# Fills, set-up order and placement of v centring and masked q in an mLSTM cross-attention and mixture-of-experts kernel

**Trace summary.** The page is one execution under the profiler, slowest core; times in us unless marked ns, Lnnn a source line. Parts: engine busy times, 40 slices in busy tenths (PEclk is TensorE's granted clock), DMA queues, the critical chain, the costliest instruction groups (busy, mean ns, idle before and its releaser), DMA issues.

```text
span 164.4 us, 2689 instructions
## 1 busy us (share of the span) xinstructions
PE 151.9 (92%) x948; PEld 110.6 (67%) x948; DVE 120.2 (73%) x266; ACT 95.5 (58%) x131; POOL 35.3 (21%) x44
## 2 busy tenths in 40 slices
PE   7999699999899899889999899899899899999970
PEld 2457367676648667567888688688688688688850
DVE  1699965586888767965494975966957958958781
ACT  4063242243355788993868577677777768768600
POOL 7860003803044100000610500501402304100000
PEclk9999999999999999999999999999999999999995
DMA  4993000440000000000698340030220000000006
GB/s 130 225 215 119 2 0 4 125 134 0 0 2 6 0 0 0 0 4 8 225 472 371 84 124 4 30 97 0 65 63 0 0 0 0 0 0 0 4 2 128
DMA packets 11541, 10.86 MB, mean 66 GB/s; under 512 B 1749, under 2 KB 10242, under 8 KB 11274
## 3 DMA queue, kind: packets, MB, share of 16 engines
q1 hardware_dynamic: 10474, 10.19, 21.2%
q10 hardware_dynamic: 1056, 0.52, 1.2%
HBM read 10.15 MB, written 0.56 MB: 65 GB/s over the span
## 4 chain that ended last, share of the span: by engine, by line
PE 51%; DVE 26%; ACT 10%; issue 7%; DMA 3%; DVEq 1%; SPq 0%; ACTq 0%
DVE h_lo L860 10%; PE ps L1259 6%; PE ps L1261 5%; PE ps L1260 5%; PE ps L1087 5%; PE ps L999 4%; ACT h_hi L516 4%; PE ps L1182 4%; PE ps L1183 4%; PE ps L1184 4%; DMA comb_all<-in_x 3%; DVE part_all L912 2%; PE ps L1070 2%; ACT h_f L512 2%; PE ps L1148 2%
## 5 line engine op out<-in xcount | busy, mean ns | idle before, releaser
L860 DVE TENSOR_TENSOR h_lo<-h_f,h_hi 128x1024 fp32r<-128x1024 f32 x30 | 43.3, 1446 | 14.0 <-ACT h_hi L516 14.0
L512 ACT ACTIVATE h_f<-ps,b_now 128x1024 f32<-128x1024 f32 x30 | 33.6, 1120 | 22.7 <-PE ps L1184 17.4
L362 POOL TENSOR_TENSOR w_lo<-raw,w_hi 128x1024 fp32r<-128x1024 f32 x8 | 20.2, 2522 | 88.0 <-DVE w_hi L685 88.0
L516 ACT ACTIVATE h_hi<-ps,b_now 128x1024 fp32r<-128x1024 f32 x30 | 33.3, 1111 | 0.0
L1259 PE MATMUL ps<-h_hi,w_hi 128*128 128x512 f32 x64 | 26.1, 408 | 1.9 <-DVE h_lo L860 1.9
L1182 PE MATMUL ps<-n_hi,w_hi 128*128 128x512 f32 x64 | 25.5, 399 | 1.4 <-ACT h_hi L516 1.4
L1261 PE MATMUL ps<-h_lo,w_hi 128*128 128x512 f32 x64 | 25.3, 396 | 0.0
L1183 PE MATMUL ps<-n_hi,w_lo 128*128 128x512 f32 x64 | 25.2, 394 | 0.0
L1260 PE MATMUL ps<-h_hi,w_lo 128*128 128x512 f32 x64 | 25.2, 394 | 0.0
L1184 PE MATMUL ps<-n_lo,w_hi 128*128 128x512 f32 x64 | 24.9, 390 | 0.0
L1259 PEld LDWEIGHTS ps<-h_hi,w_hi 128*128 128x128 f32 x64 | 12.0, 188 | 6.9 <-DVE h_lo L860 4.1
(11 more groups left out here) (188 smaller groups left out, 201.3 us busy)
## 6 DMA issues: line engine op xcount, KB each, us to landing
raw<-in_L_ffn_w SPq DMA_DIRECT2D x16, 256.0 KB, 3.1
comb_all<-comb_dram SPq DMA_DIRECT2D x1, 3072.0 KB, 11.7
comb_all<-comb_dram SPq DMA_DIRECT2D x1, 1024.0 KB, 4.8
comb_all<-in_ctx ACTq DMA_DIRECT2D x2, 256.0 KB, 5.0
comb_all<-in_x SPq DMA_DIRECT2D x2, 256.0 KB, 4.3
x<-in_x SPq DMA_DIRECT2D x2, 256.0 KB, 5.6
out<-y SPq DMA_DIRECT2D x4, 128.0 KB, 2.5
onw<-n_L_xattn_outnorm_weight SPq DMA_DIRECT2D x1, 64.0 KB, 3.9
```

The source lines that it names most:

```text
L362: pool.tensor_tensor(w_lo[:, slot, :], raw[:, slot, :], w_hi[:, slot, :].bitcast(F32), ALU.subtract).then_inc(s["p_wlo"], 1)
L512: act.activation(h_f[:, g % 2, :], src, ACT.Silu, bias=bias)
L516: act.activation(h_hi[:, g % 4, :], src, ACT.Silu, bias=bias).then_inc(s["a_hi"], 1)
L860: dve.tensor_tensor(h_lo[:, g % 4, :], h_f[:, g % 2, :], h_hi[:, g % 4, :].bitcast(F32), ALU.subtract).then_inc(s["v_lo"], 1)
```

**Starting point.**

| what | value |
|---|---|
| median of 3 runs | 166.49 us (166.38 to 167.08) |
| the profiled execution: its time, its span | 166.42 us, 164.4 us |
| PE busy | 151.9 us (92%), 948 matmuls |
| DVE busy | 120.2 us (73%) |
| ACT busy | 95.5 us (58%) |
| POOL busy | 35.3 us (21%) |
| chain that ended last | PE 51%, DVE 26%, ACT 10%, issue 7%, DMA 3% |

**Reference program.**

```python
q, k, v = layernorm(x), ctx, ctx
gate_i, gate_f = concat(q, k, v) @ w_i + b_i, concat(q, k, v) @ w_f + b_f
cs = cumsum(log_sigmoid(gate_f))
log_D = where(lower_triangle, cs[s] - cs[t] + gate_i[t], -inf);  m = max(log_D)
C = (q @ k.T) / sqrt(16) * exp(log_D - m)
h = (C / (max(abs(sum(C)), exp(-m)) + 1e-6)) @ v
x = x + per_head_norm(h) * weight
n = layer_norm(layernorm(x));  x2 = x + n + n @ mix_w + mix_b
n2 = layer_norm(x2);  p = softmax(n2 @ router_w);  keep the 2 largest p
out = x2 + sum_e p[e] * (silu(n2 @ w1[e] + b1[e]) @ w2[e] + b2[e])
```

**Change tried.** VectorE fills pick and v2 during its first microseconds, and GpSimd runs its two selections on pick ahead of the other masks. ScalarE's first reciprocal-square-root guess comes after the first copy of c_t; VectorE makes six of the eight qn tiles instead of five, and wc before them. The centring of v is divided: rows 0 to 63 where it was, rows 64 to 127 after the gate chain. The eight masking operations of q are spread over four places. a_hi is made on ScalarE, a_lo later on VectorE. On TensorE the gate product of ctx comes ahead of the transposes of q, and the dummy matmuls are fewer.

```diff
--- before.py
+++ after.py
@@ -36,7 +36,7 @@
...
-QN_BY_ACT = 5
+QN_BY_DVE = 6
 T_BANK, Z_BANK = (2, 7), (3, 3, 4, 5)
@@ -47,7 +47,7 @@
-FILL_WARM, FILL_Q, FILL_GATES, FILL_A, FILL_SUMS, FILL_HEADS, FILL_NORMS, FILL_Z, FILL_ROUTE, FILL_UP = 30, 5, 7, 3, 4, 19, 1, 1, 4, 3
+FILL_WARM, FILL_C, FILL_Q, FILL_GATES, FILL_HEADS, FILL_NORMS, FILL_Z, FILL_ROUTE, FILL_UP = 18, 2, 3, 5, 19, 1, 1, 4, 3
...
...
@@ -306,13 +306,20 @@
...
-            for t in (tri, pick, e8, head_of_row):
+            for t in (tri, e8, head_of_row):
                 k.mark(pool.memset(t[:], 1.0))
             k.mark(pool.memset(later_bf[:], 0.0))
...
             pool.tensor_tensor(eye2[:], ident[:, 0:S], ident[:, S:128], ALU.add).then_inc(s["c_small"], 1)
+
+            pool.wait_ge(s["c_zero"], 2)
+            v = pick[:]
+            k.then(pool.affine_select(out=v, in_=v, compare_op=ALU.is_ge, fill=0.0, base=0,
+                                      pattern=[[-NH, NT], [-64, 2], [0, S]], channel_multiplier=1))
+            pool.affine_select(out=v, in_=v, compare_op=ALU.is_ge, fill=0.0, base=NH - 1,
+                               pattern=[[NH, NT], [64, 2], [0, S]], channel_multiplier=-1).then_inc(s["c_pick"], 1)
             k.then(pool.affine_select(out=tri[:], in_=tri[:], compare_op=ALU.is_ge, fill=0.0, base=0,
...
@@ -337,17 +344,8 @@
...
-            v = pick[:]
-            k.then(pool.affine_select(out=v, in_=v, compare_op=ALU.is_ge, fill=0.0, base=0,
-                                      pattern=[[-NH, NT], [-64, 2], [0, S]], channel_multiplier=1))
-            pool.affine_select(out=v, in_=v, compare_op=ALU.is_ge, fill=0.0, base=NH - 1,
-                               pattern=[[NH, NT], [64, 2], [0, S]], channel_multiplier=-1).then_inc(s["c_pick"], 1)
-
-            pool.memset(v2[:], 0.0).then_inc(s["c_v2zero"], 1)
-            pool.wait_ge(s["c_v2zero"], 1)
             for b in range(2):
                 pool.memset(v2[64 * b:64 * b + 64, :, :, b, DH:DH + 1], 1.0).then_inc(s["c_v2zero"], 1)
-                pool.wait_ge(s["c_v2zero"], b + 2)
             def first_norm(half):
@@ -399,15 +397,15 @@
...
-            rsqrt_guess(0, 1, NT)
-
             for a in range(2):
                 act.wait_ge(s["t_ctx"], 4 * (a + 1))
...
                                ACT.Copy).then_inc(s["a_ct"], 1)
+                if a == 0:
+                    rsqrt_guess(0, 1, NT)
             act.wait_ge(s["v_mr0"], 1)
-            for j in range(QN_BY_ACT, NT):
+            for j in range(QN_BY_DVE, NT):
                 act.activation(qn[:, j], x1[:, j], ACT.Identity, bias=mr0[:, j:j + 1], scale=rstd[:, j:j + 1]
                                ).then_inc(s["a_qn"], 1)
@@ -420,6 +418,10 @@
...
             act.activation(lnf[:], ef[:], ACT.Ln, bias=1.0).then_inc(s["a_ln"], 1)
+            for b in range(2):
+                rows = slice(64 * b, 64 * b + 64)
+                act.wait_ge(s["v_a"], b + 1)
+                act.activation(a_hi[rows, :], a_blk[rows, b], ACT.Copy).then_inc(s["a_ahi"], 1)
             act.wait_ge(s["t_cs"], 1)
             act.wait_ge(s["v_a"], 2)
...
@@ -551,6 +553,8 @@
...
             dve.memset(c_blk[:], 0.0).then_inc(s["c_blkzero"], 1)
+            dve.memset(pick[:], 1.0).then_inc(s["c_zero"], 1)
+            dve.memset(v2[:], 0.0).then_inc(s["c_zero"], 1)
             for j in range(NT):
...
@@ -586,13 +590,13 @@
...
                                      op1=ALU.mult).then_inc(s["v_mr0"], 1)
-            for j in range(QN_BY_ACT):
+            dve.wait_ge(s["ld_gate"], 64)
+            dve.tensor_tensor(wc[:], wg[:, 1], wg[:, 2], ALU.add).then_inc(s["v_wc"], 1)
+
+            for j in range(QN_BY_DVE):
                 dve.tensor_scalar(qn[:, j], x1[:, j], mv[:, j, 0:1], rstd[:, j:j + 1], ALU.subtract, ALU.mult
                                   ).then_inc(s["v_q"], 1)
-
-            dve.wait_ge(s["ld_gate"], 64)
-            dve.tensor_tensor(wc[:], wg[:, 1], wg[:, 2], ALU.add).then_inc(s["v_wc"], 1)
             for a in range(2):
...
@@ -600,23 +604,26 @@
...
             dve.tensor_scalar(vmean[:], vsum[:], 1.0 / DH, None, ALU.mult).then_inc(s["v_vmean"], 1)
-            dve.wait_ge(s["v_vmean"], 1)
-            dve.wait_ge(s["c_v2zero"], 3)
-            for b in range(2):
+
+            def centre_v(b):
+
+                dve.wait_ge(s["v_vmean"], 1)
+                dve.wait_ge(s["c_v2zero"], 2)
                 rows = slice(64 * b, 64 * b + 64)
                 dve.tensor_tensor(v2[rows, :, :, b, 0:DH], cx[rows].rearrange("p j (h d) -> p j h d", d=DH),
...
-            def q_diag(half):
+            centre_v(0)
+
+            def q_diag(half, h):
                 dve.wait_ge(s["a_q"], 2)
                 dve.wait_ge(s["c_small"], 3)
-                for h in range(2):
-                    for jp in range(2):
-                        j2 = slice(4 * jp + 2 * half, 4 * jp + 2 * half + 2)
-                        dve.tensor_scalar(qd[:, j2, :, h], q_t[:, j2], e2[:, h:h + 1], None, ALU.mult
-                                          ).then_inc(s["v_qd"], 1)
+                for jp in range(2):
+                    j2 = slice(4 * jp + 2 * half, 4 * jp + 2 * half + 2)
+                    dve.tensor_scalar(qd[:, j2, :, h], q_t[:, j2], e2[:, h:h + 1], None, ALU.mult
+                                      ).then_inc(s["v_qd"], 1)
             dve.wait_ge(s["t_gates"], NT)
...
@@ -624,13 +631,13 @@
...
                                      op0=ALU.mult, op1=ALU.max).then_inc(s["v_absf"], 1)
-            q_diag(0)
+            q_diag(0, 0)
             dve.wait_ge(s["a_ln"], 1)
             dve.scalar_tensor_tensor(out=logf[:], in0=gates[:, :, 0:8], scalar=0.0, in1=lnf[:], op0=ALU.min,
...
             dve.tensor_reduce(h8[:], head_of_row[:], axis=AX.X, op=ALU.add).then_inc(s["v_h8"], 1)
-            q_diag(1)
+            q_diag(0, 1)
             dve.wait_ge(s["t_cs"], 1)
...
@@ -638,15 +645,6 @@
...
                                   ).then_inc(s["v_a"], 1)
-            dve.wait_ge(s["v_a"], 2)
-            for b in range(2):
-                rows = slice(64 * b, 64 * b + 64)
-                dve.tensor_copy(a_hi[rows, :], a_blk[rows, b]).then_inc(s["v_ahl"], 1)
-            dve.wait_ge(s["v_ahl"], 2)
-            for b in range(2):
-                rows = slice(64 * b, 64 * b + 64)
-                dve.tensor_tensor(a_lo[rows, :], a_blk[rows, b], a_hi[rows, :].bitcast(F32), ALU.subtract
-                                  ).then_inc(s["v_ahl"], 1)
             dve.wait_ge(s["v_small"], 1)
             dve.wait_ge(s["t_at"], 1)
...
@@ -654,6 +652,11 @@
...
             k.then(dve.tensor_tensor(top_lo[:], top_a[:], top_hi[:].bitcast(F32), ALU.subtract))
+            for b in range(2):
+                rows = slice(64 * b, 64 * b + 64)
+                dve.wait_ge(s["a_ahi"], b + 1)
+                dve.tensor_tensor(a_lo[rows, :], a_blk[rows, b], a_hi[rows, :].bitcast(F32), ALU.subtract
+                                  ).then_inc(s["v_ahl"], 1)
             dve.wait_ge(s["v_h8"], 1)
             for src, dst in ((top_hi, topx_hi), (top_lo, topx_lo)):
...
@@ -818,11 +821,14 @@
...
+            centre_v(1)
+            weigh(0)
+            weigh(1)
+            q_diag(1, 0)
+            q_diag(1, 1)
             dve.wait_ge(s["ld_mix"], 32)
             dve.wait_ge(s["c_ident"], 1)
             dve.tensor_tensor(mixw[:], mixw[:], ident[:], ALU.add).then_inc(s["v_mixw"], 1)
-            weigh(0)
-            weigh(1)
             dve.wait_ge(s["a_vecs"], 1)
             w_high(0, 0)
...
@@ -1015,28 +1021,26 @@
...
                              ).then_inc(s["t_ctx"], 1)
-            warm(FILL_Q)
-            for j in range(NT):
-                if j < QN_BY_ACT:
-                    pe.wait_ge(s["v_q"], j + 1)
-                else:
-                    pe.wait_ge(s["a_qn"], j + 1 - QN_BY_ACT)
-                pe.transpose(ps[:, j // 4, 128 * (j % 4):128 * (j % 4) + 128], qn[:, j], ident[:]
-                             ).then_inc(s["t_q"], 1)
-
-
-
             def gate_part(rows, w, j, first):
                 for b in range(2):
...
+            warm(FILL_C)
             pe.wait_ge(s["v_wc"], 1)
             for j in range(NT):
...
                 gate_part(c_t, wc[:], j, True)
+            for j in range(NT):
+                if j < QN_BY_DVE:
+                    pe.wait_ge(s["v_q"], j + 1)
+                else:
+                    pe.wait_ge(s["a_qn"], j + 1 - QN_BY_DVE)
+                pe.transpose(ps[:, j // 4, 128 * (j % 4):128 * (j % 4) + 128], qn[:, j], ident[:]
+                             ).then_inc(s["t_q"], 1)
+            warm(FILL_Q)
             for j in range(NT):
                 if j % 4 == 0:
...
@@ -1068,8 +1072,10 @@
...
                 pe.matmul(o, ident_r[:], wide_a(a_hi), start=True, stop=False)
+                pe.matmul(o, ident_bf[:], later_bf[:, None, :].to_broadcast([128, NH, S]), start=False, stop=False)
+                if n == 0:
+                    pe.wait_ge(s["v_ahl"], 2)
```

(9 more changed lines are left out.)

**Effect.** Change in run time: -2.5%.

| | before | after |
|---|---|---|
| median of 10 runs each | 166.76 us (166.38 to 168.61) | 162.72 us (162.12 to 163.93) |
| the profiled execution: its time, its span | 166.42 us, 164.4 us | 162.50 us, 160.8 us |
| PE busy | 151.9 us (92%) | 147.8 us (92%) |
| DVE busy | 120.2 us (73%) | 121.6 us (76%) |
| POOL busy | 35.3 us (21%) | 32.7 us (20%) |

The kernel is faster: ratio 0.9749, 95% interval 0.9706 to 0.9792, or 162.3 us against the 166.49 us of before. The forecast was 163.4 us.

The account below looks back on a forecast made before the run. Up to the gates a serial VectorE chain was taken as the bound, TensorE mostly filled with dummies. 1.5 + 1.25 + 0.8 = 3.6 us off, 0.5 given back: 166.49 - 3.6 + 0.5 = 163.4 us, range 162.2 to 164.9.

Parts of the forecast that it names:

- Standing behind GpSimd: Ahead of the gates: small VectorE operations no longer wait on GpSimd's large ones, so rs_in to mr0 shrinks by 1.6 to 1.9 us.
- The centring and the masked q: VectorE's gate chain: one centring leaves, up to 1.25 us; masked-q operations move away from ahead of a_blk, 0.8 us.
- a_hi and a_lo: Between a_blk and the scores: a_hi copies go to ScalarE, a_lo stands between top_lo and topx; about 0.
- The give-back: Score stage: moved masks push w_high, b1_now waits longer on w_lo, one score product is held up about 0.5 us.
- The clock: Score stage: fewer dummies drop TensorE's clock to 1.2 GHz, adding up to nine us, or five; 168.4 us; slower 0.05.

**Why the prediction held, and where it did not.**

The main cause of the gain: VectorE's serial queue up to a_blk became 3.58 us shorter, and 3.46 us of it was left at the first product with v (25.25 to 21.79 us). TensorE had to come forward with it: the gate products, which VectorE needs for the gates, were done at 15.15 us before and at 13.56 after, and with the two fills moved alone in the kernel before they were still done at 15.12. Everything after the first product with v kept its pace. The measured ratio of 0.9749 makes 4.2 us of 166.49, interval 3.5 to 4.9. The forecast of 3.1 us had the direction and the mechanism; one term of its sum was wrong, and it counted on TensorE coming forward without giving a reason.

**Standing behind GpSimd: right in the mechanism, with one cost left out.** The forecast had 1.6 to 1.9 us less between rs_in, the first small VectorE operation behind the means, and mr0, the last of the statistics, because two tiny VectorE operations had taken 0.92 and 1.85 us and had each ended with a large GpSimd operation. After the change they take 0.17 us each. From rs_in to mr0 it takes 1.73 instead of 3.25 us, 1.52 less; mr0 itself comes 1.63 us earlier. The part left out is the new place of ScalarE's first guess behind the copy of c_t: with the guess ahead of both copies the same stretch took 1.29 us, 1.96 less than before. A GpSimd fill of a tile that nobody reads, added to the changed kernel, stretched one of the two operations to 1.33 us, so it is sharing and not dependence; with the fills back on GpSimd and the clock kept up, mr0 came 1.60 us later. This is what the Trainium skill, page "SBUF — State Buffer", section "Who interferes with whom", states: `tensor_scalar` can enter a mode that takes the pair of ports that VectorE shares with GpSimd, and the later one blocks fully; the traces agree, with rs_in ending 0.03 us behind the fill.

**The centring and the masked q: right in size.** The forecast had up to 1.25 us for one centring less a sixth qn tile of 0.26, and 0.8 us for the masks. Measured: 1.06 us from mr0 to the gates and 0.89 us from the gates to a_blk. With both centrings back that first step took 1.33 us more; with the masks back the second took 0.87 us more.

**TensorE ahead of the gates: not in the forecast.** The forecast took mr0 1.5 us and the centring 1.25 us off the start of the gates, from 16.44 to about 13.7 us, and named the end of the gate products, 15.15 us, only for the centring. For that TensorE too had to be done some 1.4 us earlier, and the forecast gave no reason why it would be. It was, at 13.56 us, and the gates started at 13.75: as far as the forecast goes, this part came out right by luck. The comparable run is the one with the fills moved alone: there the first dummy matmuls took up their faster pace at 5.7 us as in the changed kernel, VectorE waited 0.54 us for TensorE, and the gates started at 15.16. So up to 1.4 of the 2.69 us at the gates needed the fewer dummies or the new order on TensorE. Neither of the two was tried alone, and how they share it stays open.

**a_hi and a_lo: right, about 0.** From a_blk to the first product with v it takes 6.03 us instead of 5.91.

**The give-back: this step failed.** In the score stage VectorE makes w_hi, GpSimd makes w_lo from it, and VectorE's tiny copy b1_now (b_now in the rows) stands behind w_lo, ahead of the next score product. The forecast said that the moved masks push w_high, that b1_now waits longer on w_lo, and that this would "hold one score product up by about 0.5 us". The first two happened: b1_now stood for 1.96 us instead of 0.91. The third did not. The score product came out at 28.83 us, and TensorE, which sets the pace there, took it at 28.89, in its step of 2.38 us. With the masks in their old places the fourth product with v started 7.10 us after the first, exactly as in the changed kernel. The sum charged a late VectorE operation in full without counting TensorE's slack: before the change the product for the same tile was ready at 31.44 us and was used at 32.34. Counted from the first product with v, it came out 0.85 us later after the change, more than the 0.5 forecast, but within this slack of 0.90 us. Only 0.06 us of it is left, so that the next operation moved there may well be paid. Without the term the sum is 166.49 - 3.6 = 162.9 us; the rest, up to 162.3, is within the interval. The traces show two amounts that no term had: 0.25 us in the last transposes of the output, and 0.3 us by which the time outside the span became shorter.

**The clock: the risk did not come true here, but it was real, and close.** The strongest way to slower was a granted clock that falls because half of the dummies are gone: 28 of 49 were left ahead of the score stage. It stood at 1.00 in the profile after, up to the last slice, and TensorE's wait for wc, the summed gate weights, was 1.09 us. But with the two fills put back on GpSimd, and so few dummies, TensorE was idle for 3.17 us, the clock fell to 0.50, the 1.2 GHz level, until about 28 us, and the runs took 166.07 to 171.38 us; sixteen more dummies in that gap brought 165.25 us at a clock of 1.00. In the profiled execution the first product with v came 7.85 us later than in the changed kernel, and mr0 only 2.24, which leaves 5.6 us by then for the fallen clock, against the forecast's nine, or five with the clock back midway. The "nine microseconds of back-to-back matmuls" of that forecast was too little, as TensorE was busy for 17.6 of the 18.0 us from the first product with v on. The lean set of dummies goes with a short chain beside it. The two also need each other the other way round: with all dummies put back the changed kernel took 166.01 us, 3.3 us more, since the transposes of ctx stand behind them. With the fills moved alone in the kernel before, of 1.91 us gained at mr0 only 1.28 reached the gates, because TensorE was still working through dummies. So the shares of the parts do not add up. What the runs show of the dummies is that too many of them stop the shorter chain from coming through.

**What to carry to other kernels.**

A tiny VectorE operation that takes a microsecond or two is a sign: look which GpSimd instruction ends at that moment, and move the large GpSimd fills into idle VectorE time, or the chain away from them. Before charging moved work against the gain, measure the slack of what consumes it; an engine can be late by as much as its consumer would have waited anyway. Dummy matmuls have to be sized again whenever the chain beside them changes: too many stand ahead of real work (3.3 us here), too few let the clock fall (168.71 against 165.25 us by the medians of all executions, 166.07 against 165.14 by the fastest ones).

**What the runs showed of the hardware that was not expected.**

- Who gets in first decides. With the same GpSimd order, rs_in slipped in between selection and fill in one execution (0.67 us, then rs_h 1.84 us) and missed the gap in another (2.48 us, for both); mr0 came at 10.98 us in the first and at 11.62 in the second.
- Not every VectorE operation is held. In the kernel before, GpSimd worked on w_lo from 27.51 to 29.87 us; the score product, which has one input in PSUM, started inside that time, at 28.37, and took its usual 0.69 us, while the four-element b_now behind it, at 28.98, took 0.91 us and ended with w_lo. Alone, in the changed kernel, b_now took 0.16 us. By the section of the Trainium skill named above, an operation with at most one SBUF input outside the two-port modes does not contend; the trace agrees.
- The first dummies run at half of their later pace, 0.43 us apart instead of 0.21, and the moment at which the pace doubles differs: 4.0 us in the trace of before, 5.7 in that after, 4.4 to 7.0 in the experiments, while the row of the granted clock says 1.00 all along. In the changed kernel mr0 depends on it through the transposes and the copy of c_t: it came at 9.38 us after and at 9.83 and 9.87 in two experiments whose edits lie behind it. Differences between single traces below some 0.5 us therefore tell little here.
